# Query rows, the order of the prologue and the W_qv load in a gated cross-attention kernel

## The diff under test

In the loop, the rows of the next block's two queries are made by VectorE at the steps 0 and 3 of an odd half instead of 2 and 4, their high parts by ScalarE at 1 and 4 instead of 3 and 5, their low parts at 2 and 5, ahead of that step's other work. The transpose of the first (`turn_q(u + 2, 0)`) is issued after the fourth P transpose of a half instead of after the sixth and a store. `norm_lo` counts on a semaphore of its own, `norm_weight` too.

In the prologue each engine's order is written out. TensorE turns only the 4 tiles of the first chunk, the DMA queue the other 22; the slots of the 14 score groups are given by `FIRST = ((0, 1, 2, 3, 5, 7, 8), (4, 6, 9, 10, 11, 12, 13))`; splits and squares run ahead of the scores on ScalarE. The stores of the first blocks and the small loads move behind the transposes.

At the end, W_qv is loaded behind the P transposes of the last unit, with the first two loads of the merge behind it, instead of ahead of those transposes. The four sums over W_qv on ScalarE all follow step 0 of the last half. The diff without the definitions and VectorE's prologue:

```diff
@@ -550,6 +550,8 @@
                 turn_p(u - 1, c)
                 if c == 1 and not first and not last:
                     turn_q(u + 1, 1)
+                if c == 2 and first:
+                    store_e(1)
                 if c == 3 and loads:
                     if not first:
                         sp.wait_ge(acc_step, 2 * (u - 2))
@@ -561,13 +563,29 @@
                     store_e(b + 1)
             if piece is not None:
                 blank_rows(*piece)
+            if last:
+                load_first()
             for c in range(NC):
                 if not last:
                     turn_p(u, c)
+                if c == 3 and norms:
+                    turn_q(u + 2, 0)
                 if c == 4:
                     store_f(u - 2, 0)
-                if c == 5 and norms:
-                    turn_q(u + 2, 0)
+
+        def load_first():
+
+            sp.wait_ge(qk_done, NC * U)
+            for n in range(4):
+                mg.load_weights(sp, n)
+            sp.wait_ge(e_out, 16 * NB)
+            for v in range(2):
+                sp.wait_ge(f_out[v], 16 * (U // 2))
+            mg.load_feats(sp, feats, 0, 0)
+            mg.load_x(sp, x, 0, 0)
+            sp.wait_ge(p_ready, NC * U)
+            mg.load_feats(sp, feats, 1, 1)
+            mg.load_x(sp, x, 1, 1)
 
         for v in range(2):
             sp.sem_inc(f_out[v], 16)
@@ -585,19 +603,14 @@
         sp.wait_ge(tail_zero, 1)
         for r in COPIES:
             sp.dma_start(raw[r:r + JR, JT - 1, :], ctx[(JT - 1) * P:J, :]).then_inc(tail_loaded, 16)
-        for c in range(2, NC):
-            for j in range(*TILES[c]):
-                if j not in BY_PE:
-                    turn_ctx(j)
-            if c == 2:
-                store_e(0)
-                mg.load_small(sp)
-            if c == 3:
-                load_x(2)
+        for j in range(TC, JT):
+            turn_ctx(j)
+        load_x(2)
         turn_q(2, 0)
+        store_e(0)
         for c in range(NC):
             turn_p(0, c)
-        store_e(1)
+        mg.load_small(sp)
         turn_q(3, 1)
         sp.wait_ge(made, 8)
         body(1, first=True, piece=(0, 1))
@@ -605,18 +618,8 @@
             body(b, piece=(BLANKS * b - BLANKS * 2 + 1, BLANKS))
         body(NB - 2, loads=False, piece=(BLANKS * (NB - 4) + 1, BLANKS))
         body(NB - 1, norms=False, loads=False)
-        sp.wait_ge(qk_done, NC * U)
-        mg.load_weights(sp)
+        sp.wait_ge(rows_blank, 16 * (NB - 2))
         body(NB, last=True, norms=False, loads=False)
-        sp.wait_ge(rows_blank, 16 * (NB - 2))
-        sp.wait_ge(e_out, 16 * NB)
-        sp.wait_ge(p_ready, NC * U)
-        for v in range(2):
-            sp.wait_ge(f_out[v], 16 * (U // 2))
-        mg.load_feats(sp, feats, 0, 0)
-        mg.load_x(sp, x, 0, 0)
-        mg.load_feats(sp, feats, 1, 1)
-        mg.load_x(sp, x, 1, 1)
         store_f(U - 1, 1)
         for v in range(2):
             sp.wait_ge(f_out[v], 16 * (U // 2 + 1))
...
@@ -827,6 +827,8 @@
                     low(u - 1, old, c)
                 if c == 0 and not (last and i):
                     pool_top(u - 1, ob, old)
+                if norms and i and c in (2, 5):
+                    query_lo(2 * b + 2 + c // 3, c // 3, row0)
                 if c == 1 and not (first and not i):
                     outputs(u - 3, b - 1 if i else b + XR - 2, old)
                 if c == 2:
@@ -843,13 +845,13 @@
                         norm_lo(b + 1)
                     if c == 5:
                         norm_weight(b + 1)
-                if norms and i:
-                    if c in (2, 4):
-                        q = c // 2 - 1
-                        query_rows(2 * b + 2 + q, b + 1, q, row0, 0)
-                    if c in (3, 5):
-                        q = c // 2 - 1
-                        query_lo(2 * b + 2 + q, q, row0)
+                if first and not i:
+                    if c == 0:
+                        norm_lo(1)
+                    if c == 1:
+                        norm_weight(1)
+                if norms and i and c in (0, 3):
+                    query_rows(2 * b + 2 + c // 3, b + 1, c // 3, row0, 0)
                 if last and not i:
                     if c == 4:
                         total_top()
...
@@ -1080,13 +1087,15 @@
                         norm_sd(b + 1)
                     if c == 4:
                         norm_hi(b + 1)
-                if norms and i and c in (3, 5):
-                    q = c // 2 - 1
-                    query_high(2 * b + 2 + q, q, row0, RK * (2 * b + 2 + q) + 2)
+                if norms and i and c in (1, 4):
+                    query_high(2 * b + 2 + c // 3, c // 3, row0, RK * (2 * b + 2 + c // 3) + 2)
                 if last and not i and c == 5:
                     total_weight()
-                if last and i and c < 4:
-                    mg.sum_part(act, c)
+                if last and i and c == 0:
+                    for n in range(4):
+                        mg.sum_part(act, n)
+                if first and not i and c == 0:
+                    norm_hi(1)
 
         def total_weight():
             act.wait_ge(hc_all, 2)
@@ -1097,46 +1106,55 @@
         norm_sd(0)
         squares(0)
         query_high(0, 0, rowbuf[0], 2)
+        squares(1)
+        split_high(0)
+        squares(2)
+        split_high(1)
+        split_high(2)
+        split_high(3)
+        squares(3)
+        split_high(4)
+        split_high(5)
+        squares(4)
+        act.wait_ge(q0_done, 1)
+        act.copy(qT[:, 0], psQ).then_inc(q0_ready, 1)
+        split_high(6)
+        split_high(7)
+        squares(5)
         query_high(1, 1, rowbuf[1], 4)
-        split_high(0)
-        split_high(1)
-        squares(1)
-        act.wait_ge(q0_done, 1)
-        act.copy(qT[:, 0], psT[0]).then_inc(q0_ready, 1)
-        turned(0)
-        split_high(2)
-        turned(2)
-        split_high(3)
-        for t in range(NC):
-            if t + 2 < NC:
-                squares(t + 2)
-            if t == 0:
-                turned(4)
-                turned(6)
-                norm_hi(0)
-            if t == 3:
-                norm_sd(1)
-            if t == 4:
-                norm_hi(1)
-            n = t if t <= LAG else LAG + 2 * (t - LAG)
-            scores(n, n % 4, 0, t)
-            if t == 5:
-                query_high(2, 0, row0, RK * 2 + 2)
-            for p in range(2 * t + 4, min(2 * t + 6, NPAIR)):
-                split_high(p)
-            if t >= LAG:
-                n = LAG + 2 * (t - LAG) + 1
-                scores(n, n % 4, 1, t - LAG)
+        scores(FIRST[0][0], 0, 0, 0)
+        split_high(8)
+        split_high(9)
+        squares(6)
+        scores(FIRST[0][1], 1, 0, 1)
+        split_high(10)
+        split_high(11)
+        scores(FIRST[0][2], 2, 0, 2)
+        norm_sd(1)
+        scores(FIRST[0][3], 3, 0, 3)
+        split_high(12)
+        scores(FIRST[1][0], 0, 1, 0)
+        query_high(2, 0, row0, RK * 2 + 2)
+        scores(FIRST[0][4], 1, 0, 4)
+        scores(FIRST[1][1], 2, 1, 1)
+        norm_hi(0)
+        scores(FIRST[0][5], 3, 0, 5)
+        scores(FIRST[0][6], 0, 0, 6)
+        scores(FIRST[1][2], 1, 1, 2)
         act.wait_ge(common, 4)
-        for c in range(NC):
-            probabilities(0, 0, c)
-            if c == 0:
-                query_high(3, 1, row0, RK * 3 + 2)
-            if c + LAST - LAG + 1 < NC:
-                n = UNIT0 + 1 + c
-                scores(n, n % 4, 1, c + LAST - LAG + 1)
-            if c == 1:
-                pool_weight(0)
+        probabilities(0, 0, 0)
+        probabilities(0, 0, 1)
+        scores(FIRST[1][3], 2, 1, 3)
+        probabilities(0, 0, 2)
+        scores(FIRST[1][4], 3, 1, 4)
+        probabilities(0, 0, 3)
+        scores(FIRST[1][5], 0, 1, 5)
+        probabilities(0, 0, 4)
+        scores(FIRST[1][6], 1, 1, 6)
+        probabilities(0, 0, 5)
+        query_high(3, 1, row0, RK * 3 + 2)
+        probabilities(0, 0, 6)
+        pool_weight(0)
         half(1, 0, first=True)
         half(1, 1, first=True)
         with act.Fori(2, NB - 1) as b:
...
@@ -1160,15 +1178,30 @@
                 pe.wait_ge(g_step, GK * (c - 2) + 1)
             pe.matmul(psN[c % 2][:, c:c + 1], onesf, csum[:, c:c + 1], start=True, stop=True).then_inc(n_done, 1)
 
-        def turn(n):
-            j = BY_PE[n]
+        def turn(j):
             pe.wait_ge(c_lo, j // 2 + 1)
-            if n >= 2:
-                pe.wait_ge(ct_out[n % 2], n // 2)
+            if j >= 2:
+                pe.wait_ge(ct_out[j % 2], j // 2)
             for s in range(2):
                 for k in range(KD):
-                    mm = pe.transpose(psT[n % 2][:, s * KD + k, :], ctxN[:, j, s, k * P:(k + 1) * P], ident)
+                    mm = pe.transpose(psT[j % 2][:, s * KD + k, :], ctxN[:, j, s, k * P:(k + 1) * P], ident)
             mm.then_inc(ct_done, 1)
+
+        def turn_query(q, out):
+            pe.wait_ge(row_step, 2 * QT + q + 1)
```

(282 more changed lines are left out.)

## The program it belongs to

```python
# x = x + tanh(g_xattn) * attention(layernorm(x), ctx)
Sim = (encoder_hc @ w1)[:, :, None] + (decoder_hq @ w2)[:, None, :] \
      + jnp.einsum('bid,bjd->bij', encoder_hc * w3, decoder_hq) + b_sim[0]
A = jax.nn.softmax(Sim, axis=2)
hq_hat = jnp.einsum('bij,bjd->bid', A, decoder_hq)
Batt = jax.nn.softmax(jnp.max(Sim, axis=2), axis=1)
hc_bar = jnp.einsum('bi,bid->bd', Batt, encoder_hc)[:, None, :]
hc_hat = jnp.broadcast_to(hc_bar, encoder_hc.shape)
feats = jnp.concatenate([encoder_hc, hq_hat, encoder_hc * hq_hat, encoder_hc * hc_hat], axis=-1)
hcq = feats @ W_qv + b_qv
# x = x + tanh(g_ffn) * ffn(layernorm(x)): a router sends each row to 2 of 8 experts
h = gelu(einsum('ecd,edf->ecf', buf, w1) + b1)
out = einsum('ecf,efd->ecd', h, w2) + b2
```

## Where the time went without the edit

| | us |
|---|---|
| time, median of 3 (2383.25 to 2384.3) | 2383.6 |
| the profiled execution: its own time, its span | 2384.36, 2382.6 |
| busy: PE, DVE, ACT, POOL | 2215.5, 1304.1, 1146.8, 143.9 |
| DMA queue of SyncE, share of 16 engines | 38.4% |
| `half(1, 0)` begins (first group of scores) | 101.70 |
| the four loads of W_qv are issued from | 1173.56 |
| last P transpose of the attention issued | 1201.79 |
| first matmul of the merge (L364) | 1218.60 |

### Its profile

The page is one execution under the profiler, slowest core; times in us unless marked ns, Lnnn a source line. Parts: engine busy times, 40 slices in busy tenths (PEclk is TensorE's granted clock), DMA queues, the critical chain, the costliest instruction groups (busy, mean ns, idle before and its releaser), DMA issues.

```text
span 2382.6 us, 34706 instructions
## 1 busy us (share of the span) xinstructions
PE 2215.5 (93%) x12045; PEld 1134.6 (48%) x12045; DVE 1304.1 (55%) x2667; ACT 1146.8 (48%) x1749; POOL 143.9 (6%) x141
## 2 busy tenths in 40 slices
PE   4799999999999999999899998599999999999997
PEld 2344444444444444444444544365564656556463
DVE  5556555555554555554366677556464555646450
ACT  4655555455555455554453334354463635446360
POOL 0000000000000000000002221201011010101101
PEclk8999999999999999999999999799999999999999
DMA  6444433444443344433578774433334353333421
GB/s 186 100 95 103 97 98 75 96 100 103 94 97 77 95 101 95 100 82 77 136 223 221 214 193 124 117 100 88 101 88 110 140 129 97 93 101 88 115 75 22
DMA packets 480081, 264.81 MB, mean 111 GB/s; under 512 B 419380, under 2 KB 419508, under 8 KB 475948
## 3 DMA queue, kind: packets, MB, share of 16 engines
q1 hardware_dynamic: 469164, 243.85, 38.4%
q0 software_dynamic: 10880, 20.52, 4.5%
HBM read 97.96 MB, written 71.52 MB: 71 GB/s over the span
## 4 chain that ended last, share of the span: by engine, by line
PE 82%; DVE 5%; DMA 4%; ACT 3%; issue 2%; SPq 1%; another core or an unknown queue 1%; POOL 1%; DVEq 0%; POOLq 0%; ACTq 0%
PE ps L1178 22%; PE ps L1194 19%; PE ps L1828 18%; PE ps L1843 17%; PE ps L1578 4%; DMA arena<-arena 3%; DMA rows<-arena 1%; SPq L526 1%; PE ps L364 1%; ACT arena L1047 1%; DVE arena L766 1%; ACT arena L1026 1%; ACT arena L1036 0%; ACT arena L995 0%
## 5 line engine op out<-in xcount | busy, mean ns | idle before, releaser
L1178 PE MATMUL ps<-arena 128*128 128x512 f16 (+1 forms) x2688 | 591.1, 373 | 64.2 <-DMA arena<-arena 61.1
L1194 PE MATMUL ps<-arena 128*128 128x512 f16 x2400 | 557.4, 381 | 0.0
L1828 PE MATMUL ps<-arena 128*128 128x320 f16 x3072 | 420.1, 300 | 17.3 <-DMA arena<-rows 17.3
L1178 PEld LDWEIGHTS ps<-arena 128*128 128x128 f16 x2688 | 257.0, 101 | 369.3 <-issue 108.1
L1843 PE MATMUL ps<-arena 128*128 128x512 f16 x1920 | 415.7, 379 | 0.0
L1026 ACT ACTIVATE arena<-ps,arena 128x512 f32<-128x512 f32 (+1 forms) x224 | 163.8, 732 | 499.1 <-PE ps L1178 499.1
L1194 PEld LDWEIGHTS ps<-arena 128*128 128x128 f16 x2400 | 235.5, 99 | 282.1 <-issue 11.8
L1828 PEld LDWEIGHTS ps<-arena 128*128 128x128 f16 x3072 | 301.1, 98 | 136.1 <-issue 17.4
L753 DVE TENSOR_REDUCE arena<-arena 128x1 f32<-128x512 f32 (+1 forms) x224 | 140.3, 626 | 312.1 <-ACT arena L1026 311.4
L1843 PEld LDWEIGHTS ps<-arena 128*128 128x128 f16 x1920 | 187.9, 98 | 225.3
L766 DVE SCALAR_TENSOR_TENSOR arena<-arena 128x512 f16<-128x512 f32 x192 | 144.1, 750 | 184.2 <-ACT arena L1047 184.2
(11 more groups left out here) (230 smaller groups left out, 1380.5 us busy)
## 6 DMA issues: line engine op xcount, KB each, us to landing
arena<-in_L_ffn_w SPq DMA_DIRECT2D x64, 1024.0 KB, 9.9
feats<-arena SPq DMA_DIRECT2D x48, 512.0 KB, 2.8
arena<-in_x SPq DMA_DIRECT2D x32, 512.0 KB, 3.6
rows<-arena SPq DMA_DIRECT2D x13, 774.0 KB, 3.8
out<-arena SPq DMA_DIRECT2D x16, 512.0 KB, 2.9
arena<-in_ctx SPq DMA_DIRECT2D x6, 1024.0 KB, 13.2
arena<-arena SPq DMA_TRANSPOSE x272, 3.1
arena<-in_L_xattn_W_qv SPq DMA_DIRECT2D x4, 1024.0 KB, 10.1
```

The costliest lines, as they stand in the source:

```text
L1178: mm = pe.matmul(out, qT[:, q, s * KD + k, :], ctxT[:, r * KD + k, a:z], start=(k == 0 and s + r == 0), stop=(k == KD - 1 and s == 1))
L1194: mm = pe.matmul(psO[q], turned, ctxN[:, j, r, :], start=(j + s + r == 0), stop=False)
L1828: mm = pe.matmul(psH[:, f % 2, h, :], w1s[:, s, k * F + f * P:k * F + (f + 1) * P], XT[:, r, k, h * HALF:(h + 1) * HALF], start=(k + s + r ...
```

## Measured

Change in run time: -4.8%.

The changed kernel takes 2269.59 us (median of 4, 2267.21 to 2271.02) against 2383.43 us (median of 4) for the kernel before: a ratio of 0.9521, 95% interval 0.9504 to 0.9537. The profiled execution has a span of 2266.3 us, 116.3 us less than before.

A forecast was written before the change was run, and what follows sets the result against it. The prediction took TensorE as the attention's limit, held up in the loop, the prologue and the end: 89 + 18 + 6 = 113 us, so 2383.6 - 113 = 2271 us, range 2254 to 2296 us.

The forecast's parts named there:

- its three terms: Savings forecast in the attention: 89 us in the loop, 18 us in the prologue, 6 us at its end.
- the place of one transpose in the DMA queue: Loop: query transpose issued some 10 us sooner removes all 14 waits and the slow clock behind each, 89 us.
- earlier rows: Loop: query rows made two steps earlier, claimed together with the sooner transpose within the 89 us, not sized separately.
- The prologue: Before the loop: most chunks split before the first score group, last scores of unit 0 about 18 us sooner.
- The end: End of the attention: P transposes no longer held 13.61 us by weights, late weights hold the merge, about 6 us left.

## Review

### Why the total came out as forecast and two of its three terms did not

**Main cause, as forecast: the place of one transpose in the DMA queue.** The kernel became faster mainly because the transpose of the next query rows is issued two P transposes and a store earlier. The forecast was that the scores of every even half waited for their query rows because the transpose of these rows stood behind the sixth P transpose in the queue, 14 times, 58.6 us in all, with about 2.2 us of half clock after each. With the loop part alone the kernel before went from 2381.7 to 2294.7 us, and no score of the loop waited for a DMA any more. In the changed kernel with only this transpose put back behind the sixth P transpose, all 14 waits returned (59.2 us) and the time was 2355.8 us. The loop, from the last scores of `half(1, 0)` to the last scores of the attention, took 946.08 us in every trace with the transpose behind the fourth P transpose and 1034 to 1035 us in the two with it behind the sixth. Of the 88.2 us, 58.6 are the waits and 29.6, 2.1 us for each, come with them. Nearly all of these 29.6 are the half clock: the two groups of 12 matmuls behind a wait took 6.8 to 7.7 us each time, where two at full clock take 5.2, and that makes 27.3 us.

**The part of that step which had no effect: earlier rows.** The forecast named both moves, the rows two steps earlier and the transpose sooner. With the rows at their old steps and only the transpose moved, the kernel took 2267.3 us, a ratio of 0.9518 to the kernel before against 0.9521 for the whole change. The rows were ready 1 us before their new slot in the queue even then.

**The prologue was mis-sized: 18 us forecast, 32.4 measured at the mark that it named.** The forecast was that the last scores of unit 0 would come 18 us sooner, because the 22 transposes of the queue, at 1.4 us each, would be the next bound. These scores begin at 58.49 us instead of 90.93, and of the 32.4 us 28.5 are left at the last scores of `half(1, 0)`. The step that failed is the size of the term: an estimate with a price for the queue, but with no sum behind it and no time at which the queue could start. The price nearly held: the 22 were issued from 22.80 to 55.60 us, 1.49 us each. But the kernel before issued its first at 44.17 and its last of 18 by 86.88, in three parts. And the queue hardly held TensorE: TensorE waited for a tile once, for 3.06 us, and the last tile landed at 57.45, 1.0 us ahead of the scores that use it. What held the groups before was ScalarE: between two of them it split and squared a later chunk, and TensorE waited for the squares, whose sums (L1161) stand ahead of the scores in its order. In the chain of waits before:

```profile
50.55 2.36 ACT arena L995 x2
52.91 1.90 ACT arena L988 x2
54.85 0.58 PE ps L1161 x2
55.44 5.16 PE ps L1178 x12
```

So before, the groups between 44 and 71 us ran at a granted clock of 0.50 to 0.53; now they follow each other at full clock (1.00) from 48 us on. From the first group to `half(1, 0)`, 21 us came from the time between the groups and 8 us from the clock within them; the first group itself started 0.9 us later. Two kernels with the new loop and the old end, one with the old prologue and one with the new, were 27.3 us apart at the end of it. Which move inside the prologue carries how much of this (the order on ScalarE, the four tiles fewer on TensorE, the order of the groups) no run separates. What the forecast should have asked is not only how long the queue takes in all, but when it can start and whether the tile that is needed next is late.

The queue's trace answers that (start, length, engine and line), first the kernel before, then the kernel after with one row for all 22:

```profile
44.17 5.77 SPq L509 DMA_TRANSPOSE arena<-arena  x4
...
53.49 6.11 SPq L509 DMA_TRANSPOSE arena<-arena  x4
...
63.87 23.01 SPq L509 DMA_TRANSPOSE arena<-arena  x10
```

```profile
22.80 32.80 SPq L509 DMA_TRANSPOSE arena<-arena  x22
```

**The end was mis-sized: 6 us forecast, -0.7 measured.** The forecast had it that, with W_qv loaded behind the last P transposes instead of ahead of them, the products would run through and the late weights would hold the merge, with about 6 us left over, a figure without a sum. The first half held: the products ended 35.8 us after the last scores instead of 49.7 us, 13.9 us sooner. The step that failed is what the late weights cost. The forecast had them land 12 us later; the load was issued 21.9 us after the last scores instead of 4.5, and its last part landed 36.0 us after them instead of 20.0, just when the products ended. Only then came the last of the sums over W_qv and the scaling and splitting, work that had run beside the products before: from the landing to the merge 11.5 us passed, and TensorE waited 11.78 us. The last of these sums ended 38.1 us after the last scores, against 40.4 us in the kernel before, so the merge could not start much sooner, however early the products ended. It came out of that wait at half clock, and the merge took 18.40 us instead of 15.70: 2.7 us, of the kind that the forecast had charged to every wait in the loop (2.2 us) and left out here. 13.9 - 11.8 - 2.7 = -0.6. The windows of the kernel after show it (start:end, length, busy us and instructions of PE, PEld, DVE, ACT, POOL, granted clock, DMA share, GB/s):

```profile
1088.00:1099.00 11.00, 0.16 (x1) 0.00 (x0) 6.78 (x25) 3.74 (x6) 0.40 (x1) 0.67 1.19 277
1099.00:1105.00 6.00, 5.06 (x12) 1.75 (x13) 5.96 (x9) 6.00 (x13) 0.00 (x0) 0.50 0.97 259
```

With the old end put back into the changed kernel the time was 2262.9 us, and TensorE waited 9.6 us among its products instead of 11.8 us ahead of the merge: the change had moved one wait to another place. The two errors, 10.5 us too little in the prologue and 6.7 us too much at the end, partly cancelled; that the total of 2271 us lies so near the measured 2269.6 is luck in that part.

TensorE's clock has two levels here, 2.4 GHz and 1.2 GHz, a granted clock of 1.00 and 0.50. A group of 12 matmuls of 512 columns takes 2.59 us at the first, 216 ns each, and 5.16 us in the prologue before at the second, 430 ns each. The Trainium skill, "TensorE: Matmul & The Clock Gate", section "Wait — 56ns, not 53.3ns?", states 215.7 and 426.7 ns from start to start; the trace agrees within 1%.

### What to carry to other kernels

In a DMA queue that is issued in program order, the place of a transfer can count more than the time at which its data are ready: look up when it was issued, what stood before it, and how long its data had been ready by then. Where a load and the transfers that it holds up both end at the same consumer, putting one behind the other may only choose which of the two is waited for: count the work that follows the load as well, here 11.5 us. A wait of TensorE can cost more than its length, at the end of a stage as in a loop: price the matmuls behind it from a row at half clock, here some 2 us behind each wait of 4.2 us and 2.7 us behind one of 11.8 us.

### What the runs showed of the hardware

Waits of about 3 us were followed by half clock in some runs and not in others. After 3.06 us of waiting in the new prologue the granted clock was 0.51 from 43.85 to 46 us, and after 2.96 us at the start of the loop a group took 4.29 us instead of 2.75. In the kernel with the transpose put back, the wait at the same place was 3.08 us, and its group took 2.75 us at a granted clock of 1.00:

```profile
73.51 2.75 PE L1211 MATMUL ps<-arena 128*128 128x512 f16 x12 [3.08 <-ACT arena L1033]
```

The 14 waits of 4.1 to 4.2 us in the old loop were all followed by slow groups, of 4.06 to 5.22 us. The first group of each prologue doesn't fit this: it took 4.24 us (4.30 us before) in the chain of waits, while the records grant 1.00 (from 30.6 us on after, from 30 us on before); why is open.
